# A two-layer feature-interaction tower: one product of the second layer split for fp32r, and the work of ScalarE, VectorE and GpSimd put in new orders

## The edit

The product of y tile 0 and copy 0 becomes a group W of its own: VectorE writes it over y tile 0 in its PSUM bank, ScalarE rounds it from there, VectorE makes the remainder, and TensorE takes it in three fp32r matmuls in place of one fp32 matmul, one chunk later. The second layer's relu moves from ScalarE into VectorE's sum (a maximum with minus the bias, and 16 times the bias added once in a tile). The squares of y tile 0 for the first layer are made by ScalarE (three activations from PSUM) in place of one multiply of VectorE and two casts. The negated parts of the embeddings are added in halves of 16 fields, at chunks 9 and 10 and at 12 and 13 (before: whole, at 9 and 11). The gathers of a tile are shared out anew, and the groups' order changes on GpSimd, VectorE and TensorE.

```diff
-L1_WITH = (None, 2, 1, 3)
+L1_WITH = (None, 1, 2, 3)
-GROUP_YX = (((1, 2, 3), (0,)), ((1, 2, 3), (1,)), ((1,), (2, 3)), ((2,), (2, 3)), ((3,), (2, 3)), ((0,), (1, 2, 3)))
+GROUP_YX = (((1, 2, 3), (0,)), ((1, 2, 3), (1,)), ((1,), (2, 3)), ((2,), (2, 3)), ((3,), (2, 3)), ((0,), (1, 2, 3)),
+            ((0,), (0,)))
...
-SHARES = (2, 2, 2, 2, 2, 2, 2, 2, 2, 1, 2, 1, 3, 2, 3, 2)
+SHARES = (2, 2, 2, 2, 2, 2, 2, 1, 2, 1, 2, 2, 3, 2, 3, 2)
-NEG1_AT, ADD1_AT, NEG2_AT, ADD2_AT = (8, 9), 9, 11, 11
-PARTS_AT = {10: ((0, 0),), 12: ((1, 0),), 13: ((2, 0), (0, 1)), 14: ((1, 1),), 15: ((2, 1),),
+NEG1_AT, ADD1_AT, NEG2_AT, ADD2_AT = (8, 9), (9, 10), (11, 12), (12, 13)
+PARTS_AT = {10: ((0, 0),), 12: ((0, 1),), 13: ((1, 0),), 14: ((2, 0),), 15: ((1, 1), (2, 1)),
...
@@ GpSimd, iteration
                 rest_by_dma(c, A)
-                if now and g == ADD1_AT:
-                    pool.wait_ge(s_neg1, (t + 2) * 2)
-                if now and g == ADD2_AT:
-                    pool.wait_ge(s_neg2, (t + 2) * 2)
+                rest_by_pool(c, X)
+                if now and g in ADD1_AT:
+                    pool.wait_ge(s_neg1, (t + 1) * 2 + ADD1_AT.index(g) + 1)
+                if now and g in ADD2_AT:
+                    pool.wait_ge(s_neg2, (t + 1) * 2 + ADD2_AT.index(g) + 1)
...
                 rest_by_pool(c, B)
...
                 rest_by_pool(c, Z)
-                if now and later and g == MOVE_AT:
-                    pool.wait_ge(s_emb, (t + 1) * 16)
-                rest_by_pool(c, X)
                 rest_by_pool(c, Y)
                 rest_by_dma(c, E)
...
@@ TensorE, pe_iteration
             if live(c - 1):
-                use_round(c - 1, Z)
+            if live(c - 2):
+                use_rest(c - 2, E, here)
+                use_rest(c - 2, Z, here, last=True)
...
             if live(c - 1):
-                pe.wait_ge(s_whole, c)
-                nc.tensor.matmul(before, w2w[:, :], whole[:, YS, :], start=False, stop=False).then_inc(s_wused, 1)
-                use_rest(c - 1, A)
+                use_round(c - 1, X)
+                use_round(c - 1, Z)
             if live(c + 1):
                 pe.wait_ge(s_stack, c + 2)
                 if live(c - 1):
-                    pe.wait_ge(s_product[E], c)
+                    pe.wait_ge(s_rest[W], c)
                 make_y(1, 0)
             if live(c - 1):
+                use_rest(c - 1, A, before)
                 use_round(c - 1, E)
                 use_round(c - 1, B)
                 dense_step()
-                use_rest(c - 1, Z)
-                use_round(c - 1, Y)
-                use_round(c - 1, X)
+                use_rest(c - 1, B, before)
+            if live(c + 1):
+                pe.wait_ge(s_p16, c + 2)
+                nc.tensor.matmul(misc[:, :], w16[:, :], p16[:, :], start=True, stop=False)
+            if live(c - 1):
+                use_rest(c - 1, X, before)
                 dense_step()
             if live(c):
...
                 use_round(c, A, first=True)
             if live(c + 1):
-                pe.wait_ge(s_p16, c + 2)
-                nc.tensor.matmul(misc[:, :], w16[:, :], p16[:, :], start=True, stop=False)
-            if live(c - 1):
-                use_rest(c - 1, B)
-            if live(c + 1):
...
                 make_y(1, 1)
+            if live(c - 1):
+                use_rest(c - 1, Y, before)
+            if live(c + 1):
...
                 make_y(1, 2)
             if live(c - 1):
-                use_rest(c - 1, X)
+                use_round(c - 1, W)
             if live(c + 1):
                 use_l1(0)
...
                 make_y(1, 3)
+            if live(c - 1):
+                use_rest(c - 1, W, before)
+            if live(c + 1):
                 for n in range(1, YS):
                     use_l1(n)
-            if live(c - 1):
-                use_rest(c - 1, E)
-                use_rest(c - 1, Y, last=True)
+            if live(c):
+                use_round(c, Y)
...
@@ ScalarE, act_iteration
             if live(c - 1):
-                round_part(c - 1, E)
+                act.wait_ge(s_product[W], c)
+                if past(c - 1):
+                    act.wait_ge(s_taken[W], c - 1)
+                nc.scalar.copy(round_of(W)[:, 0, :], ytile(0, 1 - parity)).then_inc(s_round[W], 1)
             if live(c + 1):
                 act.wait_ge(s_tp, c + 2)
                 nc.scalar.copy(stack[:, 1 - parity, :], misc_b[0:PARTS * FIELDS, 0:N]).then_inc(s_stack, 1)
-            if live(c - 2):
-                act.wait_ge(s_used[Y], c - 1)
-                sum2 = acc2[:, parity, :]
-                nc.scalar.activation(sum2, sum2, ACT.Relu, bias=bias2[:, :]).then_inc(s_relu2, 1)
+            if live(c - 1):
+                round_part(c - 1, E)
             if live(c + 1):
                 act.wait_ge(s_y, (c + 1) * YS + 1)
-                nc.scalar.copy(ysame[:, :], ytile(0, 1 - parity)).then_inc(s_ysame, 1)
-                act.wait_ge(s_raw16, c + 2)
-                for to in (again16, high16):
-                    nc.scalar.copy(p16[to, :], raw16).then_inc(s_high16, 1)
+                y0 = ytile(0, 1 - parity)
+                nc.scalar.copy(ysame[:, :], y0).then_inc(s_ysame, 1)
+                for to in (raw16, p16[again16, :], p16[high16, :]):
+                    nc.scalar.activation(to, y0[0:FIELDS, :], ACT.Square).then_inc(s_raw16, 1)
...
@@ VectorE, dve_iteration
-            if live(c):
-                dve.wait_ge(s_x, 2 * c + 2)
-                product(c, A, parity)
+            if live(c - 1):
+                y0x0 = ytile(0, 1 - parity)
+                dve.wait_ge(s_product[E], c)
+                nc.vector.tensor_tensor(y0x0, y0x0, xr[:, 1 - parity, 0, :], ALU.mult).then_inc(s_product[W], 1)
+                dve.wait_ge(s_round[W], c)
+                if past(c - 1):
+                    dve.wait_ge(s_used[W], c - 1)
+                nc.vector.tensor_tensor(rest_of(W)[:, 0, :], y0x0, round_of(W)[:, 0, :].bitcast(F32), ALU.subtract)\
+                  .then_inc(s_rest[W], 1)
...
-                dve.wait_ge(s_relu2, c - 1)
+                dve.wait_ge(s_used[Z], c - 1)
                 sum2 = acc2[:, parity, :]
...
-                    nc.vector.tensor_tensor(z2[:, :], sum2, z2[:, :], ALU.add).then_inc(s_z2, 1)
-            if live(c + 1):
-                dve.wait_ge(s_ysame, c + 2)
-                nc.vector.tensor_tensor(raw16, ytile(0, 1 - parity)[0:FIELDS, :], ysame[0:FIELDS, :], ALU.mult).then_inc(s_raw16, 1)
+                    nc.vector.scalar_tensor_tensor(z2[:, :], sum2, floor2[:, :], z2[:, :], ALU.max, ALU.add).then_inc(s_z2, 1)
+            if live(c):
+                dve.wait_ge(s_x, 2 * c + 2)
+                product(c, A, parity)
             if live(c):
                 dve.wait_ge(s_rot1, (c + 1) * ROT_DONE)
                 product(c, B, parity)
...
                 product(c, X, parity)
+                product(c, Y, parity)
             if live(c + 1):
                 make_l1(0)
             if live(c):
-                product(c, Y, parity)
                 product(c, Z, parity)
...
             if live(c):
-                if not live(c + 1):
-                    dve.wait_ge(s_wused, c)
-                nc.vector.tensor_tensor(whole[:, YS, :], ytile(0, parity), xr[:, parity, 0, :], ALU.mult).then_inc(s_whole, 1)
                 product(c, E, parity)
```

More of the change, by code:

```diff
@@ L40 @@
           ((0, 7), (1, 8), (1, 12), (0, 1)), ((0, 14), (1, 4), (0, 0), (1, 0)))
-L1_WITH = (None, 2, 1, 3)
-GROUP_YX = (((1, 2, 3), (0,)), ((1, 2, 3), (1,)), ((1,), (2, 3)), ((2,), (2, 3)), ((3,), (2, 3)), ((0,), (1, 2, 3)))
-A, B, X, Y, Z, E = range(6)
+L1_WITH = (None, 1, 2, 3)
+GROUP_YX = (((1, 2, 3), (0,)), ((1, 2, 3), (1,)), ((1,), (2, 3)), ((2,), (2, 3)), ((3,), (2, 3)), ((0,), (1, 2, 3)),
+            ((0,), (0,)))
+A, B, X, Y, Z, E, W = range(7)
 GROUPS = len(GROUP_YX)
@@ L51 @@
 BY_DMA = (A, E)
-BY_POOL = (B, X, Y, Z)
+BY_ENGINE = (B, X, Y, Z, W)
 SLOT, W_AT = {}, {}
-for of in (BY_DMA, BY_POOL):
+for of in (BY_DMA, BY_ENGINE):
     room = 0
@@ L59 @@
         room += GROUP_SIZE[k]
-DMA_TILES, POOL_TILES = (sum(GROUP_SIZE[k] for k in of) for of in (BY_DMA, BY_POOL))
-SPLITS = DMA_TILES + POOL_TILES
+DMA_TILES, ENGINE_TILES = (sum(GROUP_SIZE[k] for k in of) for of in (BY_DMA, BY_ENGINE))
+POOL_TILES = ENGINE_TILES - GROUP_SIZE[W]
+SPLITS = DMA_TILES + ENGINE_TILES
 ROT_DONE = 16 * 2
@@ L132, in dlrm_tower @@
         w2n = sb("w2n", [P, DMA_TILES, CIN], F32R)
-        w2w = sb("w2w", [P, CIN])
         bias2 = sb("bias2", [P, 1])
+        floor2 = sb("floor2", [P, 1])
+        bias2s = sb("bias2s", [P, 1])
         stack = sb("stack", [PARTS * FIELDS, 2, N], BF16)
@@ L140, in dlrm_tower @@
         xr = sb("xr", [P, 2, XS, N])
-        whole = sb("whole", [P, YS + 1, N])
+        whole = sb("whole", [P, YS, N])
         sums = sb("sums", [P, DMA_TILES, N])
@@ L144, in dlrm_tower @@
         raw = sb("raw", [P, POOL_TILES, N])
-        high = sb("high", [P, POOL_TILES, N], F32R)
```

(76 more changed lines are left out.)

## The program it belongs to

```python
e = stack([tbl_f[ids[:, f]] for f in range(32)], axis=1)      # (1024, 32, 64): rows gathered from 32 tables
def _cin_layer(h, h0, W, b):                                  # all pairs of fields, for each of the 64 columns d
    Wr = W.reshape(W.shape[0], h.shape[1], h0.shape[1])
    return relu(einsum('bhd,bmd,ohm->bod', h, h0, Wr) + b[None, :, None])
x1 = _cin_layer(e, e, W1, b1)                                 # 128 outputs from 32 x 32 pairs
x2 = _cin_layer(x1[:, :64], e, W2, b2)                        # 128 outputs from 64 x 32 pairs
z = sum(concatenate([x1[:, 64:], x2], axis=1), axis=-1)       # (1024, 192)
h = concatenate([z, dense_ctx], axis=1)
h = relu(h @ W_top1 + b_top1); h = relu(h @ W_top2 + b_top2)
y = h @ W_top3
```

## Baseline

| what | before |
|---|---|
| median of three runs | 2310.74 us |
| the profiled execution: its own time, its span | 2319.19 us, 2317.4 us |
| PE, PEld busy | 2159.7 us (93%), 1439.8 us (62%) |
| DVE, ACT, POOL busy | 1884.2 us (81%), 1583.7 us (68%), 1859.0 us (80%) |
| chain that ended last | PE 71%, DMA 9%, DVE 6%, SPq 5%, POOL 4%, issue 3%, ACT 3% |
| GpSimd's remainders (L318) | x512, 1403.0 us, 3001 ns each |
| gathers in the loop, issued by GpSimd (L294) | x224, 230.6 us, 1029 ns each |
| mean granted TensorE clock | 0.978 of full speed |

### Its profile

How to read it: one execution, slowest core, us unless ns; L and a number is a source line. 1 busy time by engine, 2 the same in 40 slices (tenths; PEclk the granted TensorE clock), 3 DMA queues, 4 the chain that set the end, 5 groups by cost and what they waited for, 6 DMA issues and landing times.

```text
span 2317.4 us, 24806 instructions
## 1 busy us (share of the span) xinstructions
PE 2159.7 (93%) x8300; PEld 1439.8 (62%) x8300; DVE 1884.2 (81%) x1952; ACT 1583.7 (68%) x1816; POOL 1859.0 (80%) x1052
## 2 busy tenths in 40 slices
PE   0899999999999899999999999999999989999999
PEld 0466666666666566666666666666666656666665
DVE  2787789878989789987788778987899878888881
ACT  1676677766767677767676667776777766766763
POOL 7797888977988788888787778887889877667672
PEclk9899999999999999999999999999999999999999
DMA  3667867777767777777676677776877776666762
GB/s 80 161 164 168 187 152 167 163 178 170 163 153 170 177 177 169 164 174 179 153 167 148 159 170 171 161 171 166 190 168 164 163 176 161 160 150 145 167 158 48
DMA packets 133680, 372.85 MB, mean 161 GB/s; under 512 B 26737, under 2 KB 27505, under 8 KB 130610
## 3 DMA queue, kind: packets, MB, share of 16 engines
q0 software_dynamic: 47360, 226.53, 48.9%
q1 hardware_dynamic: 86194, 144.75, 20.0%
HBM read 11.51 MB, written 0.00 MB: 5 GB/s over the span
## 4 chain that ended last, share of the span: by engine, by line
PE 71%; DMA 9%; DVE 6%; SPq 5%; POOL 4%; issue 3%; ACT 3%; ACTq 0%; POOLq 0%; DVEq 0%
PE misc L410 16%; PE acc L420 15%; PE acc L419 15%; PE acc L427 14%; PE ybank L405 4%; PE acc L466 4%; DMA yrot<-ysame 4%; POOL low L318 2%; SPq L265 2%; DVE raw L643 2%; SPq L266 2%; DMA xr<-xr 2%; DMA emb<-land 1%; POOL emb L294 1%; DMA land<-in_tbl,idxs 1%
## 5 line engine op out<-in xcount | busy, mean ns | idle before, releaser
L318 POOL TENSOR_TENSOR low<-raw,high 128x1024 fp32r<-128x1024 f32 (+1 forms) x512 | 1403.0, 3001 | 60.3 <-ACT high L561 50.8
L643 DVE TENSOR_TENSOR raw<-ybank,xr 128x1024 f32<-128x1024 f32 (+1 forms) x512 | 680.6, 1350 | 40.3 <-DMA xr<-xr 35.9
L561 ACT CAST high<-raw 128x1024 fp32r<-128x1024 f32 (+1 forms) x512 | 570.4, 1149 | 73.4 <-DVE raw L643 65.6
L643 DVE TENSOR_TENSOR sums<-ybank,xr 128x1536 f32<-128x1536 f32 x256 | 448.8, 1753 | 76.5 <-ACT xr L566 46.0
L410 PE MATMUL misc<-whole,w1t 128*128 128x512 f32 x1024 | 500.8, 612 | 0.0
L419 PE MATMUL acc<-high,w2h 128*128 128x512 f32 x1152 | 458.2, 398 | 31.9 <-ACT high L561 31.9
L312 POOL DMA_DIRECT2D minus<-sums x256 | 268.6, 1049 | 259.2 <-PE acc L420 233.4
L420 PE MATMUL acc<-high,w2l 128*128 128x512 f32 x1152 | 459.1, 398 | 0.0
L559 ACT ACTIVATE minus<-sums 128x1536 fp32r<-128x1536 f32 x256 | 380.9, 1488 | 7.5 <-PE acc L427 1.3
L566 ACT ACTIVATE xr<-misc 64x512 f32<-64x512 f32 x256 | 151.5, 592 | 340.5 <-PE misc L410 337.2
L427 PE MATMUL acc<-low,w2h 128*128 128x512 f32 x1152 | 378.7, 419 | 0.0
(11 more groups left out here) (77 smaller groups left out, 1894.2 us busy)
## 6 DMA issues: line engine op xcount, KB each, us to landing
minus<-sums POOLq DMA_DIRECT2D x256, 768.0 KB, 6.2
yrot<-ysame SPq DMA_DIRECT2D x128, 224.0 KB, 2.6
xr<-xr SPq DMA_DIRECT2D x128, 224.0 KB
xr<-xr SPq DMA_DIRECT2D x128, 192.0 KB
xr<-xr SPq DMA_DIRECT2D x128, 160.0 KB, 2.4
emb<-neg POOLq DMA_DIRECT2D x16, 1024.0 KB, 6.9
xr<-xr SPq DMA_DIRECT2D x128, 96.0 KB, 2.4
xr<-xr SPq DMA_DIRECT2D x128, 64.0 KB
```

The source lines that it names most:

```text
L318: nc.gpsimd.tensor_tensor(rest_of(k), product_of(k), round_of(k).bitcast(F32), ALU.subtract)\
L561: nc.scalar.copy(round_of(k), product_of(k)).then_inc(s_round[k], 1)
L643: nc.vector.tensor_tensor(product_of(k), y, x, ALU.mult).then_inc(s_product[k], 1)
```

## A guess before measuring

TensorE, 93% busy, was taken to bound the kernel. From 2310.7 us, 27 us for the split product and 22 us for stalls at a tile's switch were taken away: 2262 us, range 2205 to 2312.

## Measured

The kernel now needs 3.6% less time.

The changed kernel takes 2231.76 us (median of four runs, 2228.82 to 2235.77) against 2315.6 us of the kernel before (median of four runs, 2306.68 to 2320.72): 0.964 of it, with a 95% interval of 0.960 to 0.968, or 84 us less. The forecast was a gain of 49 us.

What follows compares the result with a forecast made beforehand.

Steps and rivals of the forecast that it cites:

- The first term: TensorE, steady chunks: three fp32r matmuls replace the fp32 product of y tile 0 and copy 0; 0.21 us a chunk, 27 us.
- The second: Stalls at a tile's switch: a quarter of TensorE's 86 us of waits for VectorE's products and ScalarE's roundings goes, 22 us.
- The 0.91 us read from the chain: TensorE, each chunk: cost of the fp32 product of y tile 0 and copy 0 as two passes, against 0.70 us split.
- one gather fewer: Tile's switch: one gather fewer (1.03 us each) precedes ScalarE's wait for the new rows, which itself stays.
- waited for a chunk later: Tile's switch: the additions of the remainders, now in halves, are waited for a chunk later; part of the 22 us.
- Slower if VectorE's standing still for ScalarE's rounding reaches TensorE: VectorE, each chunk: if 0.45 us reaches TensorE, 31 us more, 2341 us; slower by over 1% given 0.09.
- the 0.5 us of the forecast: ScalarE, each chunk: three squares and one rounding replace a relu and two casts, about 0.5 us more, engine 68% busy.

## Afterwards

### Why the prediction was right in direction and short by 35 us

The forecast was 2262 us, a gain of 49 us from two terms: 27 us on TensorE for the product taken in three fp32r matmuls, and 22 us from the slow steps at a tile's switch. It measured 2231.8 us, inside the range of 2205 to 2312 us, and 84 us under the kernel before. The first term stood on the right mechanism. The second had the wrong one, and that its gain came all the same, and larger, was luck.

The main cause is that the additions of the negated parts into the embeddings now go as DMAs of 512 KB in four chunks, not of 1 MB in two. With whole additions put back alone the changed kernel took 2314.4 us, so that nearly its whole gain was gone. With whole additions cut to an eighth of their bytes, and every engine's schedule as in that run, it took 2218.5 us. And the kernel before with halves alone (and the casts of the parts moved to suit) took 2262.1 us, 55 us less than before.

The trace of the kernel before shows the way from there to TensorE. While 1 MB is being added, SyncE's issues of copies of x take longer, in one step four of six 1.0 to 1.5 us in place of 0.6 us. The turned copy of y tile 0, which it issues next, then goes out behind GpSimd's next remainder DMA of 768 KB and not ahead of it, and lands 6.3 us after its issue in place of 2.4 to 2.6 us. VectorE waits for it (44.3 us in all before, 1.3 us after), TensorE waits for VectorE's products, and then TensorE runs on at 1.2 GHz for a while: a pair of matmuls that takes 0.86 us took 1.71 us behind such a wait, and the granted clock was 0.86 in that step of 24.16 us, where a steady one takes 16.18 us at 1.00. VectorE's wait for the copies of x themselves did not fall (35.9 and 35.8 us).

On such sharing the page "DMA: Bandwidth & Descriptors" of the Trainium skill, section "Queues, rings and completion order", says that each DMA engine goes round its queues a packet at a time. The trace agrees for the remainder DMA: from 1106 to 1110.5 us GpSimd's queue moved 123 packets of 6 KB and SyncE's 104 of 2 KB, where SyncE's alone moved 318 in 2.5 us of a quiet stretch. It does not show it for the addition: from 1097.5 to 1101 us only GpSimd's queue moved, though SyncE had issued copies from 1098.03 us on. Whether halves help by fewer bytes at a time or by their shorter packets (4 KB in place of 8 KB), no run tells apart.

Point by point:

- "TensorE's term of 0.21 us a chunk, 27 us." The mechanism held and the size was off. A steady chunk went from 16.18 to 16.04 us, 18 us over the run; with the product as one fp32 matmul again it was 16.20 us, or 20 us. The 0.91 us read from the chain held some 0.05 us that belongs to whichever matmul comes behind the transposes; the product itself takes 0.86 us in another place, and 0.86 - 0.70 = 0.16 us. The page "FP8 and Floating Point Precision" of the Trainium skill, section "TensorE Precision Notes", gives true fp32 four passes through the array. Four of this trace's 0.233 us would be 0.93 us, an estimate; the measured 0.86 us decides.
- "The stalls are 86 us because ScalarE waits 60.3 us for the new rows, and a quarter of it goes." This is the step that failed: two waits of TensorE were put down to one cause. ScalarE's wait is still 60.0 us, the step that it lengthens is still 22.8 us (22.7 before), and TensorE's wait for ScalarE's roundings is 36.5 us (31.9 before); one gather fewer changed nothing there. The other wait, 54.2 us for VectorE's products, came from late copies, and 44.3 us of VectorE's waiting for the turned y tile stood in the same view. It fell to 4.3 us, not by a quarter. The halves were named in the forecast, but only as something that is waited for a chunk later.
- What the sum left out is the clock. After a wait of 5.0 us for VectorE's products, for one, the matmuls of TensorE ran on at half speed. The time at the lower clock fell from about 102 to 62 us, estimated from the mean clocks of 0.978 and 0.986; half of that difference, 20 us, is then what TensorE's shorter waits gave beyond themselves. On the page "TensorE: Matmul & The Clock Gate" of the Trainium skill, section "HAM oscillation — how this bites in real kernels", the penalty is reckoned in the same way, as time at the lower clock times the share of the rate that is lost.
- "Slower if VectorE's standing still for ScalarE's rounding reaches TensorE." VectorE does stand, 123.9 us in 128 waits, and none of it shows as a wait of TensorE: the steady chunk is 16.04 us without a gap. ScalarE's busy time grew by 56 us, 0.44 us a chunk against the 0.5 us of the forecast, and cost nothing either.
- The orders. With whole additions the new orders, the split and all else make only 0.996 of the kernel before, since the two steps of a tile that follow the additions (a step is one chunk, from one of ScalarE's copies of y tile 0 to the next) grow to 21.9 and 21.3 us in them, from 18.8 us in the old orders. With halves they are worth 20 to 30 us more than halves alone (2231.8 against 2262.1 us, taken at different times; 0.964 against 0.974 of before), 18 to 20 us of it the split. With VectorE's product with the turned tile placed ahead of group Y again, the kernel took 2249.3 us, 0.963 of before, so what that order gives isn't settled. In the new orders the turned y tile goes out about 1.4 us ahead of GpSimd's remainder DMA (0.5 us before), and the excess of the steps that follow neither an addition nor the new rows fell from 42 to 10 us, where halves alone left 36 us; that the one makes the other is not tested. Why the new orders bear a whole addition less well than the old ones wasn't tried either. The traces show that the addition there is issued just behind the first copy of x and not 2.2 us ahead of it, that the turned y tile then follows a remainder DMA in all 14 cases, and that VectorE's wait for the copies of x is 59.4 us against 35.9 us.

### What to carry to other kernels

When an engine's wait ends with another engine's product, follow that product one step further back before it is put into a sum: here the wait behind it was for a DMA, in the same view. A large DMA off the critical path can be a cost where small DMAs on the path share its engines; cutting it in two, in different chunks, was worth more here (55 us) than 0.16 us of TensorE work in each chunk (20 us). Look also at which large DMA a small one is issued just behind. And price a wait of TensorE with the slow matmuls that follow it.

### What was not expected of the hardware

- Additions of 1 MB, 16 in the run, cost 91 to 96 us against additions of 128 KB in the same places, some 6 us each. The halves, 32 in all, cost about 13 us (2231.8 against 2218.5 us).
- A copy of 224 KB took 6.5 us to land, not 2.6 us, when it was issued 1.2 us behind a 768 KB DMA of GpSimd's, and for 4.5 us the two queues moved about as many packets each, of 2 and of 6 KB.
- A wait of TensorE cost more than its length: with the whole additions 47 us more of waits came with about 72 us more at the lower clock, by estimate 36 us of lost work, and the run was 83 us longer.
- An fp32 matmul of 512 columns took 0.86 us, 3.7 times an fp32r one (0.233 us), and a matmul right behind bf16 transposes 0.29 us in place of 0.23 us.
